# A graph attention block: the order of the prologue, one wait on GpSimd, and ten extra products on TensorE

## What was changed

TensorE spreads all four heads of a_heads before the transposes of pair 0. Five products of a tile of ones with itself, whose result nothing reads, stand ahead of the wait for a_heads and five more behind the transposes. GpSimd waits for `wa_lo` before it computes `wo_lo`.

```diff
+            def keep_busy(times):
+
+                for _ in range(times):
+                    pe.matmul(ffn[:, 0:N], ones[:, :], ones[:, :], start=True, stop=True)
+
             pe.wait_ge(ones_set, 1)
+            keep_busy(5)
             pe.wait_ge(a_in, 16)
-            spread_a(range(0, 2))
+            spread_a(range(0, H))
             pe.wait_ge(ident_set, 1)
             transpose_h(0)
-            spread_a(range(2, H))
+            keep_busy(5)
             pe.wait_ge(ident_r_set, 1)
...
                 pool.tensor_tensor(wh_lo[:, :, c], wh_raw[:, :, c], wh_hi[:, :, c].bitcast(F32),
                                    ALU.subtract).then_inc(wh_lo_set, 1)
+            pool.wait_ge(wa_lo_set, 1)
             pool.wait_ge(wo_hi_set, 1)
             pool.tensor_tensor(wo_lo[:, :, 0:O], wo_raw[:, :, :], wo_hi[:, :, 0:O].bitcast(F32),
                                ALU.subtract).then_inc(wo_lo_set, 1)
```

## The program it belongs to

```python
h = jnp.maximum(_layernorm(x, axis=-1), 0.0)          # x: 64 x 128 x 256
def _gat_heads(x, adj, W, a):
    Wh = jnp.einsum('bnf,hfo->bhno', x, W)            # W: H x 256 x 256
    f1 = jnp.einsum('bhno,ho->bhn', Wh, a[:, :O])
    f2 = jnp.einsum('bhno,ho->bhn', Wh, a[:, O:])
    e = f1[:, :, :, None] + f2[:, :, None, :]
    e = jnp.where(e > 0, e, 0.01 * e)
    e = jnp.where(adj[None, None] > 0, e, -1e9)
    attn = jax.nn.softmax(e, axis=-1)
    return jnp.einsum('bhnm,bhmo->bhno', attn, Wh)
h = elu(_gat_heads(h, adj, W_heads, a_heads))         # 4 heads, then joined
out = elu(_gat_heads(h, adj, W_out[None], a_out[None])[:, 0])
y = jnp.maximum(out @ w1 + b1, 0.0) @ w2 + b2 + out
x = x + _layernorm(y) * ln_gamma + ln_beta
```

## Where the time went without the edit

| what | before |
|---|---|
| time, median of 3 runs | 767.88 us (767.67 to 768.41) |
| the profiled execution: its own time, its span | 767.67 us, 765.9 us |
| busy share of the span: TensorE, VectorE, ScalarE, GpSimd | 94%, 81%, 73%, 60% |
| chain that ended last, first 45 us | TensorE and VectorE in turn; 19.4% issue |
| TensorE: pair 0's first, third projection start, last one ends | 12.39, 20.50, 26.46 us |
| TensorE: pair 1's first projection starts | 36.06 us |

### Its profile

How to read it: one execution, slowest core, us unless ns; L and a number is a source line. 1 busy time by engine, 2 the same in 40 slices (tenths; PEclk the granted TensorE clock), 3 DMA queues, 4 the chain that set the end, 5 groups by cost and what they waited for, 6 DMA issues and landing times.

```text
span 765.9 us, 16834 instructions
## 1 busy us (share of the span) xinstructions
PE 721.7 (94%) x5480; PEld 703.0 (92%) x5480; DVE 617.9 (81%) x1931; ACT 562.0 (73%) x1510; POOL 456.8 (60%) x593
## 2 busy tenths in 40 slices
PE   6599999999999999999999999999999999999753
PEld 3489999999999999999999999999999999999742
DVE  7657888888888888888888888898888888988741
ACT  4257777877787778777877778778877788787622
POOL 7132566565766676566666765666657656665535
PEclk9899999999999999999999999999999999999975
DMA  6000011111101111111001111110011111100100
GB/s 216 28 28 3 1 43 42 43 43 42 42 11 34 42 42 42 43 42 43 16 28 42 43 42 43 43 43 26 17 43 42 43 42 43 43 29 1 29 28 28
DMA packets 29834, 29.61 MB, mean 39 GB/s; under 512 B 1970, under 2 KB 29618, under 8 KB 29746
## 3 DMA queue, kind: packets, MB, share of 16 engines
q1 hardware_dynamic: 29746, 28.52, 12.1%
HBM read 20.13 MB, written 8.39 MB: 37 GB/s over the span
## 4 chain that ended last, share of the span: by engine, by line
PE 91%; DVE 4%; issue 2%; ACT 2%; POOL 1%; DMA 0%; POOLq 0%; DVEq 0%; ACTq 0%
PE at_ps L446 15%; PE wh_ps L364 8%; PE mix_ps L369 8%; PE mix_ps L364 8%; PE wh_ps L365 8%; PE wh_ps L369 8%; PE mix_ps L365 8%; PE ffn_ps L364 4%; PE ffn_ps L365 4%; PE ffn_ps L369 4%; PE ffn_ps L497 4%; PE sc_ps L435 4%; PE sc_ps L424 2%; PE wh_ps L379 2%; PE ffn_ps L506 2%
## 5 line engine op out<-in xcount | busy, mean ns | idle before, releaser
L364 PE MATMUL wh_ps<-wh_hi,hT_hi 128*128 128x344 f32 x384 | 137.4, 360 | 10.3 <-issue 6.0
L364 PE MATMUL mix_ps<-wo_hi,hc_hi 128*128 128x258 f32 x512 | 130.3, 291 | 0.8 <-ACT wh L704 0.8
L1103 POOL TENSOR_TENSOR prob<-prob,pinv 128x512 f32<-128x512 f32 x64 | 66.6, 1040 | 105.3 <-DVE pinv L853 105.3
L446 PE MATMUL at_ps<-probT,wh 128*128 128x128 f32 x1024 | 125.6, 276 | 2.2 <-DVE y L863 1.6
L365 PE MATMUL mix_ps<-wo_lo,hc_hi 128*128 128x258 f32 x512 | 126.0, 283 | 0.0
L365 PE MATMUL wh_ps<-wh_lo,hT_hi 128*128 128x344 f32 x384 | 124.5, 327 | 0.0
L446 PEld LDWEIGHTS at_ps<-probT,wh 128*128 128x128 f32 x1024 | 119.3, 192 | 4.8 <-issue 2.2
L649 ACT ACTIVATE prob<-masked,nshift 128x128 f32<-128x128 f32 x256 | 99.8, 392 | 22.3 <-DVE masked L848 22.2
L1136 POOL TENSOR_TENSOR yg<-yn,gamma_b 128x512 f32<-128x512 f32 x32 | 41.6, 1299 | 120.0 <-ACT yn L620 120.0
L364 PEld LDWEIGHTS mix_ps<-wo_hi,hc_hi 128*128 128x128 f32 x512 | 97.1, 190 | 1.2 <-ACT hc_hi L685 1.2
L365 PEld LDWEIGHTS mix_ps<-wo_lo,hc_hi 128*128 128x128 f32 x512 | 96.7, 189 | 0.0
(11 more groups left out here) (121 smaller groups left out, 1920.9 us busy)
## 6 DMA issues: line engine op xcount, KB each, us to landing
x_sb<-in_x SPq DMA_DIRECT2D x32, 256.0 KB, 3.0
xr<-in_x SPq DMA_DIRECT2D x32, 256.0 KB, 3.2
out<-out_sb SPq DMA_DIRECT2D x32, 256.0 KB, 2.2
wh_raw<-in_L_gnn_W_heads SPq DMA_DIRECT2D x2, 512.0 KB, 4.6
wo_raw<-in_L_gnn_W_out SPq DMA_DIRECT2D x1, 1024.0 KB, 7.2
w_raw<-in_L_gnn_w SPq DMA_DIRECT2D x2, 256.0 KB, 7.0
a_out_b<-in_L_gnn_a_out SPq DMA_DIRECT2D x1, 256.0 KB, 8.0
b_b<-in_L_gnn_b SPq DMA_DIRECT2D x1, 128.0 KB, 6.2
```

Of the source, the lines that this page charges most:

```text
L364: pe.matmul(dst, w_hi[c], m_hi[c], start=(c == 0), stop=False)
L446: last = pe.matmul(at_v[:, c * N:(c + 1) * N], wh[:, par, b, c * P:(c + 1) * P], probT[:, b, c // 2, :], start=True, stop=True)
L1103: pool.tensor_tensor(prob[:, b, :, :], prob[:, b, :, :], pinv[:, b, :].rearrange("p (h m) -> p h m", m=1).to_broadcast([P, H, N]), ALU.mul ...
```

## Timing with the edit

The kernel now needs 0.65% less time.

| what | before | after |
|---|---|---|
| time, median of 6 runs each | 767.86 us (767.56 to 768.41) | 762.98 us (761.80 to 764.53) |
| ratio after to before, 95% interval | | 0.9935, 0.9922 to 0.9948 |
| the profiled execution: own time, span | 767.67 us, 765.9 us | 764.53 us, 762.7 us |
| pair 0's third projection starts | 20.50 us | 17.05 us |
| rows of f2 of pair 0 start on TensorE (L412) | 27.48 us | 23.19 us |

The change is 4.9 us faster by the medians. The profiled execution of after is the slowest of its six, 1.5 us above the median, and shows 3.2 us less span. The kernel before was timed again beside the experiments: 16 executions with a median of 768.3 us, and a seventeenth of 4024 us that is left out.

What follows compares the result with a forecast made beforehand. The prediction took everything behind the prologue to follow VectorE's chain: the wait frees about 5.3 us, the reorder returns part, and the hold on f1's operation leaves 3.7 us won, giving 764.2 us, 8 in 10 between 760.8 and 766.4.

Steps and rivals of the forecast that it cites:

- VectorE's two operations on wa: Prologue, VectorE: 3.39 and 2.2 us, read as held by GpSimd's two big subtractions; the wait frees about 5.3 us.
- The reorder gives part of it back: Prologue: two more spreads take 3.75 us before the transposes; wa_lo ends near 16.6, the third projection starts near 17.6 us.
- VectorE's small operation on f1: Prologue: GpSimd's subtractions, begun at 16.7, hold it until 23.3 us; it began at 26.98 before, so 3.7 us won.
- the end of the four spreads at 11.0 us: TensorE, prologue: all four spreads end near 11.0 us instead of 7.25; transposes, hT_hi and hT_lo near 13.4.
- The idle products cost nothing and may bring the faster pace: TensorE, prologue: perhaps 0.16 instead of 0.29 us a matmul before the projections, ending near 22 instead of 26.5 us.
- the first five would speed the spreads: TensorE, prologue: the first five idle products already make the spreads fast, up to 6.5 us won; doubted.
- The copy of the first projection might be held too: VectorE, prologue: held until 23.3 us, third projection 3.4 us later than before, time 771.3 us; slower had chance 0.06.

## Afterwards

### Why the prediction was right

The main cause of the 4.9 us is the one wait on GpSimd. Added to the kernel before by itself, it gave 761.83 us against 768.3 (ratio 0.9917); with the wait taken out, the change took 769.86 us (ratio 1.0019). Without the idle products the change took 763.91 us, a ratio of 0.9937 against 0.9935 with them, and its trace reaches the rows of f2 and pair 1's first projection within 0.01 us of the whole change. The new order of the spreads (TensorE's products that spread a_heads over the partitions) costs 1.64 us on the traces.

- *VectorE's two operations on wa, the cast and the subtraction that split it, are held by GpSimd's two big subtractions.* Shown. With GpSimd waiting they take 0.17 and 0.18 us instead of 3.39 and 2.26; without the wait, 3.24 and 2.26, ending with GpSimd's operations to 0.03 us. The Trainium skill, page "SBUF — State Buffer", section "Who interferes with whom", says that GpSimd and VectorE share a pair of ports, that a cast or tensor_scalar in a two-port mode, or an operation with two SBUF inputs against a GpSimd operation that reads SBUF, contends for it: one holds the pair for its whole instruction and "the other **fully blocks**". This case's traces agree: the cast, the subtraction of two SBUF tiles (2.26 us) and the tensor_scalar on f1 (1.26 us) were held; the copy that reads PSUM (0.52 us) wasn't. Whether the cast and the tensor_scalar ran in a two-port mode no run shows.
- *The reorder gives part of it back.* Right. With all four spreads ahead of the transposes, VectorE's reduction of heads 2 and 3 stands behind a later hT_lo (the low part of the transposed input), and wa_lo ends at 16.22 us; in the old order with the wait it ends near 14.24. On the path that follows this costs 1.64 us (rows of f2 at 23.19 against 21.55 us): f1's operation begins some 0.5 us later and is then held for 1.1 us. In time, the wait with the new order took 763.91 us and the wait alone 761.83, but their intervals overlap.
- *VectorE's small operation on f1 is held until GpSimd is done, which caps the gain.* Right: forecast 23.3 us, measured 22.84. Two terms were mis-sized. I put the end of the four spreads at 11.0 us, two times 3.75 us for a pair of them; the second pair started 3.57 us after the first and the transposes followed at 10.6. hT_lo, wa_lo and GpSimd's subtractions all came 0.3 to 0.5 us earlier than forecast. And I set the time at which the held operation ends (23.3) against the time at which it began before (26.98), although it ended at 27.15 there; that left out its own 0.17 us. So 4.29 us were won at the rows of f2 instead of 3.7.
- *The idle products cost nothing and may bring the faster pace.* They cost nothing and brought nothing that counts. The faster pace came at 15.3 us with them and near 16.5 without, both ahead of the third projection at 17.05, which waited for VectorE's copy. I had credited them with ending the projections earlier; the projections brought the pace themselves. With the wait on GpSimd alone it was there by 17.52 us; the kernel before, where TensorE stood still for 4.30 us between the second and the third projection, got it at 24.9. That the first five would speed the spreads I doubted, rightly: 3.78 us against 3.75.
- *The copy of the first projection might be held too, and the time be 771.3 us.* It wasn't: 0.52 us with GpSimd busy beside it, and 0.52 before with GpSimd idle.

The forecast of 764.2 us lies 1.2 us above the measured 762.98. Of that, 0.6 us are the two terms above, some 0.46 for the earlier end of GpSimd's work and 0.17 for the operation's own length. The rest can't be assigned: the lead in the one execution profiled was 4.60 us at 708 us and 3.2 at the end, and the six runs spread over 2.7 us. The three with a mean granted clock of 0.978 took 761.8 to 762.9 us, the three with 0.973 took 763.0 to 764.5.

### What to carry to other kernels

When an operation of 16 columns on VectorE takes microseconds, look for the GpSimd operation that ends with it, and order the two by who is on the critical path: a wait that holds GpSimd's work back, added by itself, took this kernel from 768.3 to 761.83 us. In its trace 1.3 us of the lead came from TensorE, which no longer stood still ahead of its third projection and so got to its faster pace sooner: a hold can cost a second time on the engine that waits for it. Moving the GpSimd work back moves the hold too, so look for the next small VectorE operation that it will meet. Products that are there to raise TensorE's pace are worth something only where TensorE's own work is what the end waits for; here ten of them moved the rows of f2 by 0.01 us.

### What the runs showed of the hardware that was not expected

Near its end the profiled execution of the change ran 3.4 us at the lower granted clock (0.51 between 708.3 and 711.7 us) where the kernel before kept it, behind the same wait of 1.52 us; without the idle products the clock fell in that region too (0.68 on average from 708 to 724 us), with the wait alone it did not (1.00 from 700 to 724). It took 1.4 us of the lead in the change. Whether it comes from the execution or from the change was not tried. The clock does differ between executions of one kernel: 16 of the kernel before range from a mean granted clock of 0.980 (766.45 us) to 0.968 (770.2 us).

At the start of the profiled executions (until 24.9 us in the kernel before, 15.3 in the change) the granted clock of the profile reads 1.00, although matmuls of 344 columns start 0.29 us apart there, which is the level of 1.2 GHz. For that stretch the pace was read from the matmuls.

A held operation shows in the timeline as busy, not as waiting: the cast of 16 columns stands there with 3.4 us, and no idle time ahead of it tells of the hold.
